# Attention and expert layer on eight cores: K weight and context loaded in pieces, the first four K jobs run together, the context's second half ahead of the Q weight

**Profile.** The page is one execution under the profiler, slowest core; times in us unless marked ns, Lnnn a source line. Parts: engine busy times, 40 slices in busy tenths (PEclk is TensorE's granted clock), DMA queues, the critical chain, the costliest instruction groups (busy, mean ns, idle before and its releaser), DMA issues.

```text
span 388.2 us, 7052 instructions; the slowest of 8 cores (385.9 to 388.2 us)
## 1 busy us (share of the span) xinstructions
PE 378.7 (98%) x2238; PEld 298.8 (77%) x2238; DVE 284.9 (73%) x724; ACT 194.3 (50%) x487; POOL 180.3 (46%) x229
## 2 busy tenths in 40 slices
PE   6999999999999999999999999999999999999996
PEld 4888768776868787767887887888778788888884
DVE  1764887889777988979887674287859955664666
ACT  3245783578887796877546544114323332342211
POOL 3500174254553378574743749334425345553431
PEclk9899999999999999999999999999999999999999
DMA  7771436000597496662230252311514344253402
GB/s 200 199 244 64 134 127 176 1 3 3 162 206 183 117 243 159 129 135 57 81 84 30 82 157 77 94 54 27 136 54 124 95 108 108 81 137 83 135 1 108
DMA packets 38452, 42.69 MB, mean 110 GB/s; under 512 B 3328, under 2 KB 23808, under 8 KB 38416
## 3 DMA queue, kind: packets, MB, share of 16 engines
q1 hardware_dynamic: 37552, 40.68, 39.2%
q10 hardware_dynamic: 864, 1.57, 1.1%
HBM read 34.90 MB, written 6.82 MB: 107 GB/s over the span
## 4 chain that ended last, share of the span: by engine, by line
PE 91%; DVE 3%; DMA 2%; issue 2%; ACT 1%; DVEq 0%; SPq 0%; ACTq 0%
PE bank L1143 22%; PE bank L1168 20%; PE bank L1009 12%; PE bank L1066 11%; PE bank L1018 6%; PE bank L1086 5%; PE bank L1105 5%; PE bank L1031 3%; PE bank L1050 3%; DMA c_in<-ctx_dram 2%; PE bank L1000 2%; PE bank L971 1%; DVE x L947 1%; PE bank L1123 1%; PE bank L1115 1%
## 5 line engine op out<-in xcount | busy, mean ns | idle before, releaser
L669 POOL TENSOR_SCALAR probs<-probs,row_inv 128x384 f32<-128x384 f32 (+1 forms) x128 | 71.0, 570 | 87.4 <-DVE row_inv L860 87.3
L947 DVE SCALAR_TENSOR_TENSOR x<-bank,gates,x 128x512 f32<-128x512 f32 x128 | 89.7, 743 | 17.8 <-PE bank L1168 17.6
L732 ACT ACTIVATE probs<-neg_scores,neg_max 128x384 f32<-128x384 f32 (+1 forms) x128 | 74.7, 588 | 11.6 <-DVE neg_max L851 11.5
L687 POOL TENSOR_TENSOR values_lo<-raw_expert,values_hi 128x512 fp32r<-128x512 f32 x32 | 41.3, 1291 | 76.8 <-ACT values_hi L770 76.8
L851 DVE CUSTOM_DVE_ANT_0 neg_scores<-bank,window 128x384 f32<-128x384 f32 (+1 forms) x128 | 62.7, 516 | 8.8 <-PE bank L1031 4.1
L778 ACT ACTIVATE active_hi<-bank 128x512 fp32r<-128x512 f32 x32 | 19.2, 598 | 83.5 <-PE bank L1143 60.5
L1066 PE MATMUL bank<-ident,probs 128*128 128x128 f32 x352 | 52.4, 277 | 0.6 <-ACT probs_t L514 0.6
L1168 PE MATMUL bank<-values_hi,active_hi 128*128 128x512 f32 x128 | 51.4, 402 | 0.0
L1143 PE MATMUL bank<-x_t_hi,keys_hi 128*128 128x512 f32 x128 | 50.5, 394 | 0.8 <-DVE active_lo L935 0.8
L1066 PEld LDWEIGHTS bank<-ident,probs 128*128 128x128 f32 x352 | 40.6, 141 | 13.1 <-issue 3.7
L1168 PE MATMUL bank<-values_hi,active_lo 128*128 128x512 f32 x128 | 50.0, 391 | 0.0
(11 more groups left out here) (120 smaller groups left out, 658.0 us busy)
## 6 DMA issues: line engine op xcount, KB each, us to landing
raw_expert<-L_ffn_keys_dram SPq DMA_DIRECT2D x32, 256.0 KB, 3.2
raw_expert<-L_ffn_values_dram SPq DMA_DIRECT2D x32, 256.0 KB, 2.7
stack_k<-k_scratch SPq DMA_DIRECT2D x12, 320.0 KB, 7.5
stack_q<-q_scratch SPq DMA_DIRECT2D x12, 256.0 KB, 4.9
c_in<-ctx_dram SPq DMA_DIRECT2D x4, 512.0 KB, 8.5
x_in<-x_dram SPq DMA_DIRECT2D x4, 512.0 KB, 8.5
k_scratch<-k_stage SPq DMA_DIRECT2D x4, 512.0 KB, 4.5
q_scratch<-q_stage SPq DMA_DIRECT2D x4, 512.0 KB, 4.0
```

The source lines that it names most:

```text
L669: pool.tensor_scalar(p, p, row_inv[:, u % RING:u % RING + 1], 1.0, ALU.mult, ALU.mult).then_inc(normed, 1)
L687: pool.tensor_tensor(split_w[what][1][:, n % 2, :], raw_expert[number % NRAW][:], split_w[what][0][:, n % 2, :].bitcast(F32), ALU.subtract ...
L732: act.activation(probs[:, u % RING, lo:hi], neg_scores[:, u % NSM, lo:hi], ACT.Exp, bias=neg_max[:, u % RING:u % RING + 1], scale=-1.0, ac ...
L947: dve.scalar_tensor_tensor(out=x2[blk][:, t, :], in0=bank[value_ring(n * TB + t)][:], scalar=gates[:, blk, t, e:e + 1], in1=x2[blk][:, t, ...
```

**Timings so far.**

| | us |
|---|---|
| time, median of 3 runs | 390.31 (390.14 to 391.37) |
| profiled execution: its time | 389.95 |
| profiled execution: spans of the 8 cores | 385.9 to 388.2 |
| granted TensorE clock, by core | 0.994 to 1.0 of full |
| TensorE matmul busy on the slowest core | 378.7 (98%) |
| VectorE / ScalarE / GpSimd busy | 284.9 / 194.3 / 180.3 |
| 0 to 10 us: TensorE busy, granted clock | 6.23, 1.00 |
| 10 to 20 us: TensorE busy, granted clock | 10.00, 0.83 |
| 10 to 20 us: VectorE / ScalarE / GpSimd busy | 7.53 / 2.93 / 5.82 |
| context pair (512 KB), median from issue to landing | 8.5 |
| K weight half (512 KB), median from issue to landing | 7.6 |

**Computes.**

```python
# per core: x, ctx are 1024 x 512; Wq, Wk, Wv, Wo are 512 x 512; 16 heads of 32
def xattn(Q, K, V):                       # Q = layernorm(x), K = V = ctx
    q = Q @ Wq + bq; k = K @ Wk + bk; v = V @ Wv + bv     # split into heads
    scores = q @ k.T / sqrt(32)           # only keys within 128 of the query are kept
    return softmax(scores) @ v @ Wo + bo
def ffn(x):                               # 16 experts, 512 -> 128 -> 512
    p = sigmoid(x @ expert_sel.T); top 4, their p normed, times route_scale
    return sum over the chosen e of gate_e * (relu(x @ keys[e]) @ values[e])
x = x + xattn(layernorm(x), ctx, ctx)
x = x + ffn(layernorm(x))
```

**Change tried.** The K weight is loaded, rounded and split in four pieces of 128 rows (256 KB) instead of two halves of its columns (512 KB), and VectorE splits them all. The context is loaded by single tiles (256 KB), the first four of them between the K pieces. The loads of `x` come behind those, then the context's second half, and then the Q weight, whose load waits for the splits of two K pieces. The first four K jobs are run together: with each K piece TensorE makes that piece's products for all four, on 256 tokens at a time (96 matmuls of 256 columns instead of 48 of 512). Behind them come the transposes of `x` and of the context's second half, and two K jobs of the second half stand ahead of the two Q jobs. Fillers are cut from 34 to 14. `TIMES`, the table of sorting keys, has new values throughout, and so has `MOVED_BY_ACT` (which engine copies a transposed unit of attention); both are left out of the diff.

```diff
@@ -36,9 +36,9 @@
 
 
 PRODUCTS = ((0, 0), (0, 1), (1, 0))
-HALVES = (("k", 0), ("k", 1), ("q", 0), ("q", 1), ("v", 0), ("v", 1), ("o", 0), ("o", 1))
+HALVES = (("k", 0), ("k", 1), ("k", 2), ("k", 3), ("q", 0), ("q", 1), ("v", 0), ("v", 1), ("o", 0), ("o", 1))
 RAW_HALF = 2
-SPLIT_BY_DVE = (2, 3, 4, 6, 7)
+SPLIT_BY_DVE = (0, 1, 2, 3, 5, 7, 8, 9)
 
 RING = 10
 NSM = 4
@@ -46,172 +46,178 @@
 PARTS = 3
 NRAW = 4
 
-STARTUP_JOBS = (("tc", 0), ("tc", 1), ("tc", 2), ("tc", 3), ("k", 0, 0), ("k", 1, 0), ("tx", 0), ("tx", 1), ("k", 2, 0),
-                ("tx", 2), ("tx", 3), ("k", 3, 0), ("tc", 4), ("tc", 5), ("q", 0, 0), ("tc", 6), ("tc", 7), ("q", 1, 0))
-FILL_JOBS = (("k", 0, 1), ("k", 1, 1), ("k", 2, 1), ("k", 3, 1), ("v", 0), ("v", 1), ("v", 2), ("v", 3), ("v", 4),
+STARTUP_JOBS = (("tc", 0), ("tc", 1), ("tc", 2), ("tc", 3), ("k", 0, 0), ("k", 1, 0), ("k", 2, 0), ("k", 3, 0), ("tx", 0),
+                ("tx", 1), ("tc", 4), ("tc", 5), ("tx", 2), ("tc", 6), ("tc", 7), ("tx", 3), ("k", 0, 1), ("q", 0, 0), ("k", 1, 1), ("q", 1, 0))
+STARTUP_BANKS = (0, 1, 2, 3, 4, 0, 1, 7, 2, 3, 4, 0, 1, 2, 3, 4, 0, 1, 2, 3)
+FIRST_STEPS = (("job", "tc", 0), ("job", "tc", 1), ("first", 0, 0), ("first", 0, 1), ("job", "tc", 2), ("first", 0, 2),
+               ("job", "tc", 3), ("first", 0, 3), ("first", 1, 0), ("first", 1, 1), ("first", 1, 2),
+               ("job", "k", 0, 0), ("job", "k", 1, 0), ("job", "k", 2, 0), ("job", "k", 3, 0))
+FILL_JOBS = (("k", 2, 1), ("k", 3, 1), ("v", 0), ("v", 1), ("v", 2), ("v", 3), ("v", 4),
              ("q", 2, 0), ("q", 3, 0), ("tx", 4), ("tx", 6), ("tx", 5), ("tx", 7), ("q", 0, 1), ("q", 1, 1), ("v", 5),
              ("v", 6), ("v", 7), ("q", 2, 1), ("q", 3, 1))
 JOBS = STARTUP_JOBS + FILL_JOBS
 JOBS_ON_TWO = 6
 SCORES_ON_THREE = 84
 VALUES_ON_FOUR = 32
-WARM = {("job", "tc", 0): 7, ("job", "tc", 2): 9, ("begin", "k", 0, 0, 0): 7, ("job", "tx", 1): 2, ("job", "tx", 3): 5, ("begin", "q", 0, 0, 0): 4}
+WARM = {("job", "tc", 0): 7, ("job", "tc", 1): 1, ("first", 0, 0): 6}
 PV_TILES = ((0, 1, 2, 3, 4), (3, 4, 5, 6, 7))
 LN_ORDER = tuple(range(NT))
-MOVED_BY_ACT = tuple(c == "1" for c in "0010011101001000001...
+MOVED_BY_ACT = tuple(c == "1" for c in "0000011110010011011...
 
 TIMES = {
...
 }
 
 
@@ -234,10 +240,11 @@
     for n in range(2, RUNS + 1):
         raws += ([("keys", n)] if n < RUNS else []) + [("values", n - 1)]
     table = {
-        "job": in_parts("begin", "job", JOBS, lambda job: 1 if job[0] in ("tc", "tx") else PARTS),
+        "job": list(FIRST_STEPS) + in_parts("begin", "job", JOBS[8:], lambda job: 1 if job[0] in ("tc", "tx") else PARTS),
         "round": of("round", [job for job in JOBS if job[0] != "v"]), "evac": of("evac", JOBS), "store": of("store", stored),
-        "load_weight": of("load_weight", HALVES[2:]), "weight": of("weight", HALVES), "weight_lo": of("weight_lo", HALVES),
-        "load_context": [("load_context",)], "load_rest": [("load_rest",)], "load_tokens": of("load_tokens", (2, 3)),
+        "load_weight": of("load_weight", HALVES[4:]), "weight": of("weight", HALVES), "weight_lo": of("weight_lo", HALVES),
+        "load_context": [("load_context",)], "load_sel": [("load_sel",)], "load_rest": [("load_rest",)],
+        "load_x": of("load_x", (0, 1)), "load_tokens": of("load_tokens", (2, 3)),
         "ln_stats": of("ln_stats", LN_ORDER), "ln_rstd": of("ln_rstd", LN_ORDER), "ln_apply": of("ln_apply", LN_ORDER),
         "sel": [("sel",)], "sel_split": [("sel_split",)],
         "score": of("score_rows", range(0, ROW_UNITS, HG)) + of("score", range(ROW_UNITS, UNITS)),
@@ -360,8 +367,8 @@
         logits_sb = x2_norm[0:2 * NE, 0, :]
 
 
-        got_c, got_x = ([sem(f"got_{n}{i}") for i in range(NT // 2)] for n in "cx")
-        got_raw = [sem(f"got_raw{i}") for i in range(2)]
+        got_c, got_x = [sem(f"got_c{t}") for t in range(NT)], [sem(f"got_x{i}") for i in range(NT // 2)]
+        got_k, got_raw = [sem(f"got_k{piece}") for piece in range(C)], [sem(f"got_raw{i}") for i in range(2)]
         got_sel, got_const, got_bias = sem("got_sel"), sem("got_const"), {n: sem(f"got_bias_{n}") for n in "qk"}
         got_stack = [sem(f"got_stack{i}") for i in range(2)]
         got_res = [sem(f"got_res{blk}") for blk in range(NB)]
@@ -393,12 +400,16 @@
 
         def half_of(name, half, whole):
 
-            if name in "kq":
+            if name == "k":
+                return whole[:, half]
+            if name == "q":
                 return whole[:, :, half * (D // 2):(half + 1) * (D // 2)]
             return whole[:, half * RAW_HALF:(half + 1) * RAW_HALF]
 
         def raw_of(name, half):
-            return raw_rows[:, weight_number(name, half) % 2].rearrange("p (c n) -> p c n", c=C if name in "kq" else RAW_HALF)
+            if name == "k":
+                return raw_rows[:, half // 2, half % 2 * D:half % 2 * D + D]
+            return raw_rows[:, weight_number(name, half) % 2].rearrange("p (c n) -> p c n", c=C if name == "q" else RAW_HALF)
 
         def weight_number(name, half):
             return HALVES.index((name, half))
@@ -416,7 +427,7 @@
 
         def job_ring(number):
 
-            return number % 5 if number < startup_jobs else (0, 7)[number % 2] if number < jobs_on_two else 0
+            return STARTUP_BANKS[number] if number < startup_jobs else (0, 7)[number % 2] if number < jobs_on_two else 0
 
         jobs = [it[1:] for it in items if it[0] == "job"]
 
@@ -529,17 +540,17 @@
         with nc.Block() as block:
             @block.sync
             def _(sp):
+                def load_k_piece(c):
+                    sp.dma_start(raw_of("k", c), weight_in["k"][c * P:(c + 1) * P, :]).then_inc(got_k[c], 16)
+
                 def load_raw_weight(name, half):
                     number = weight_number(name, half)
                     sp.dma_start(raw_of(name, half),
                                  half_of(name, half, weight_in[name].rearrange("(c p) n -> p c n", p=P))
                                  ).then_inc(got_raw[number % 2], 16)
 
-                def load_c(pair):
-                    blk, first = divmod(2 * pair, TB)
-                    sp.dma_start(c_in[blk][:, first:first + 2, :],
-                                 ctx_in[0, 2 * pair * P:2 * (pair + 1) * P, :].rearrange("(t p) d -> p t d", p=P)
-                                 ).then_inc(got_c[pair], 16)
+                def load_c(t):
+                    sp.dma_start(c_in[t // TB][:, t % TB, :], ctx_in[0, t * P:(t + 1) * P, :]).then_inc(got_c[t], 16)
 
                 def load_x(pair):
                     blk, first = divmod(2 * pair, TB)
@@ -552,11 +563,13 @@
                                  allow_slow_non_contiguous=True).then_inc(got_bias[n], 16)
 
                 load_c(0)
-                load_raw_weight("k", 0)
                 load_c(1)
-                load_raw_weight("k", 1)
-                load_x(0)
-                load_x(1)
+                load_k_piece(0)
+                load_k_piece(1)
+                load_c(2)
+                load_k_piece(2)
+                load_c(3)
+                load_k_piece(3)
                 load_bias("k", bk)
                 load_bias("q", bq)
                 for it in items:
@@ -566,16 +579,21 @@
                             wait_weight_lo(sp, weight_number("v", half))
                         load_x(args[0])
                     elif kind == "load_context":
-                        load_c(2)
-                        load_c(3)
+                        for t in range(TB, NT):
+                            load_c(t)
+                    elif kind == "load_x":
+                        load_x(args[0])
+                    elif kind == "load_sel":
+                        sp.dma_start(sel_raw[:], sel).then_inc(got_sel, 16)
                     elif kind == "load_rest":
-                        sp.dma_start(sel_raw[:], sel).then_inc(got_sel, 16)
                         sp.dma_start(bias_v[:], bv.partition_broadcast(P)).then_inc(got_const, 16)
                         sp.dma_start(bias_o[:], bo.partition_broadcast(P)).then_inc(got_const, 16)
                         sp.dma_start(scale_col[:], route_scale.partition_broadcast(P)).then_inc(got_const, 16)
                     elif kind == "load_weight":
 
-                        wait_weight_lo(sp, weight_number(*args) - 2)
+                        number = weight_number(*args)
+                        for earlier in ((0, 1), (2, 3))[number - C] if number < C + 2 else (number - 2,):
+                            wait_weight_lo(sp, earlier)
                         if args[0] == "o":
                             sp.wait_ge(job_full, nth("job", "tx", NT - 1))
                         load_raw_weight(*args)
@@ -699,7 +717,10 @@
                             act.wait_ge(job_full, nth("job", "v", NT - 1))
                         elif name == "v" and half == 0:
                             act.wait_ge(job_full, nth("job", "k", GROUPS - 1, 1))
```

(116 more changed lines are left out.)

**Estimate beforehand.** The first context tiles and K weight were taken to bound the start, TensorE the end. Gains of 7.4 us, less 4 for waiting and 0.5 for half-width products, gave 2.9: 390.31 to 387.4 us, range 385.4 to 389.9.

**Effect.** The edit saved 1.0% of the run time.

| | before | after |
|---|---|---|
| time, median of 6 runs each, us | 390.84 (390.14 to 392.66) | 386.54 (386.08 to 387.32) |
| ratio, 95% interval | | 0.9896 (0.9871 to 0.9921) |
| spans of the eight cores, us | 385.9 to 388.2, median 387.4 | 382.6 to 385.0, median 383.7 |
| TensorE matmuls | 2238, of them 34 fillers | 2266, of them 14 fillers |

The change made the kernel 1.0% faster, by some 4 us. In some executions of the kernels tried further down, one or more cores showed a lower granted clock and took longer, and the medians there leave these executions out.

What follows compares the result with a forecast made beforehand.

Steps and rivals of the forecast that it cites:

- Products start early: At the first K jobs: products start at about 7.3 us instead of 13.74, gaining 4.5 us plus 0.8.
- Fillers go: In the start, the later filler matmuls are cut, gaining 1.16 + 0.92 = 2.1 us.
- TensorE waits behind the four jobs: Ahead of the next K job: twelve VectorE evictions (8.6 us) against about 4.5 us of TensorE work, costing some 4 us.
- Half-width products: In the first four K jobs: half-width products with as many weight loads cost perhaps 0.5 us.
- The clock: In the start: gaps between the pieces keep the granted clock low; named only on the other side, without its own size.
- the rival: Low clock, slow half-width products until about 20 us, eviction queue, attention losing a microsecond: 391.6 us; chance of slower 0.07.
- The later stages: From the start to the end: whatever the start saves reaches the end, less what the attention stage cannot take up; unsized.
- its likely case: Whole kernel: net gain 2.9 us, to 387.4 us; chance 0.80 of being faster by over 0.3%.

**Why the time fell by 4 us, and how far the forecast of 2.9 us held.**

**Main cause.** Work on K begins earlier and more evenly over the cores. In the kernel before, no K product could start until four context tiles and half of the weight's columns were in and split (first product at 13.0 us on the median core, 14.3 on the last); after, a quarter of the weight's rows and two tiles are enough (8.8 and 9.5). With the first four K jobs run whole again, and 16 fillers ahead of them instead of 7, the kernel took 389.1 us instead of 386.5; on its slowest core 0.7 us were these fillers'. With products in pieces but loads of 512 KB again (and six fillers added that bring the changed kernel to 384.9), it took 387.8. The two overlap and are not added. The second cause is the eleven fillers cut behind the first K product, below.

TensorE's instructions up to the first V matmul, each counted from its start to the next one's, add up to the gain there (us, mean of the eight cores; 57.0 before, 54.5 after). The first K product comes 4.2 earlier, and the fillers take 2.8 less. Four transposes of the attention units (0.6) now stand behind the first V matmul. Against that, the transposes take 2.3 more (0.9 of it for two context tiles that stood ahead of the first product before), the K and Q products 1.4 more, and the waits that the profile names 1.4 more.

**Products start early (counted at 4.5 + 0.8 = 5.3 us): right in kind, too large.** The last piece was usable at 12.84 us, as forecast (12.9), but the first product came at 9.03 instead of 7.3. The first piece landed at about 7.1 us (5.5 after its issue at 1.6) and not at 6; its cast then stood behind that of the second context tile on ScalarE until 7.45, and VectorE was splitting that tile until 8.28. So some 28 products, not 36, had begun by the time the last piece was usable. The four jobs ended at 21.69 us instead of 20.4. Running them whole cost 2.6 us of time, and 1.4 us on the cores that nothing else disturbed.

**Fillers go (2.1 us): right, as far as the noise lets one say.** The kernel before with its last eleven fillers taken out, and nothing else, took 387.9 us instead of 390.0 (ratio 0.9951, 0.9903 to 0.9999). On the slowest core they took 2.5 us of TensorE where only 1.1 us of waiting was to be covered. Over the stretch in which they stood the median core became 1.8 us faster; the rest came from loads that landed earlier.

**TensorE waits behind the four jobs (4 us): right in cause, and near in size by offsetting errors.** Twelve evictions were counted at 8.6 us against 4.5 us of work for TensorE. Eleven stand ahead of the fifth K job and take 6.8 us without a gap, from 22.52 to 29.34 on the slowest core, against 3.9 us of transposes. The wait there is 3.9 us, of 7.8 between the jobs' end at 21.69 and the fifth job at 29.48. But 0.7 us of it come from `x`, which landed late on that core and so delayed the layer norm that stands ahead of the evictions, and that was not in the forecast. On the five cores where `x` landed in time the wait is 3.1 to 3.2 us. With `x` loaded earlier all eight cores were like these five in this, and the kernel took 385.8 us.

**Half-width products (0.5 us): right in rate, too small in all.** They start 0.119 us apart, 96 of them in 11.4 us, where 48 full ones take 10.9 (0.227 apart). But up to the first V matmul the K and Q products took 29.0 us on a core with the clock up, and 28.0 with the four jobs run whole: 1.0 us, the rest of it where products and transposes take turns.

**The clock (left to the rival): happened, elsewhere.** No gap between pieces lowered it, since the products ran on without one. It fell on five of eight cores behind the wait for VectorE, where the old fillers had been cut: on the slowest core the 12 matmuls of the fifth job took 4.21 us, against 2.8 on the three others. In all it cost these five cores 1.5 us. Six fillers put back there gave 384.9 us instead of 386.5. The forecast should have held about 1.5 us against the change in its likely case.

**The later stages ("what the start saves should reach the end"): the gain reached the end, and 0.8 us came on top.** The stretch from the first V matmul to the end, 330 us long, became 0.8 us shorter on the median core (330.0 to 329.2), and the sum had nothing for it. Up to the first V matmul the gain was 2.7 us there, close to the 2.9 forecast for the whole kernel. All steps behind it have new sorting keys and another choice of the engine that copies a transposed unit. With the new start and the old order from the first V job on, the kernel took 391.1 us, so the new order is needed to keep the gain; how much it would give alone stays open.

So the forecast named the main terms, but that their sum came so near is in part luck: the early start was counted too high and the half-width products too low, the wait was sized from two wrong terms, and the clock, the late `x` and the later stages stood at nothing.

**What to carry to other kernels.**

In this kernel the start is paid by the core whose loads land last, so smaller first loads and products that need little data gain more in the time than a typical core shows. Fillers are work like any other: compare what they take with the wait that is left without them, and put them where the wait has moved. Jobs that end together queue on the engine that evicts them, behind whatever that engine still has to do, so a late load of other data can open the queue late. A schedule tuned for one start need not hold behind another.

**What the runs showed of the hardware.**

- The granted clock of TensorE fell to the lower of its levels, 1.2 GHz, behind a stretch in which TensorE made small transposes with gaps and then was idle for 1.48 us, on five of eight cores with the same program and the same idle 1.48 us; with six fillers of 1.65 us there it stayed up on all eight. The Trainium skill, "TensorE: Matmul & The Clock Gate", section "Wait — 56ns, not 53.3ns?", has 426.7 and 215.7 ns from start to start at 512 columns for the two levels. The trace agrees at the low level (31.12 to 31.55 us, 0.43) and is slower at the high one (0.227).
- The first loads reached the cores of one execution unevenly: with loads of 512 KB the first K product came between 8.4 and 11.6 us, with loads of 256 KB and otherwise the same kernel between 8.0 and 8.9 (7.9 to 9.5 in the profile of after).
- What a core has lost by its first V matmul it keeps: in after, 54.4 and 55.9 us there became 383.7 and 385.0 at the end.
